# Retention attention: keys and values of a pair regrouped over two PSUM banks and two engines

**Profiler page.** How to read it: one execution, slowest core, us unless ns; L and a number is a source line. 1 busy time by engine, 2 the same in 40 slices (tenths; PEclk the granted TensorE clock), 3 DMA queues, 4 the chain that set the end, 5 groups by cost and what they waited for, 6 DMA issues and landing times.

```text
span 613.8 us, 15487 instructions
## 1 busy us (share of the span) xinstructions
PE 442.0 (72%) x4017; PEld 392.9 (64%) x4018; DVE 333.7 (54%) x1584; ACT 275.3 (45%) x956; POOL 264.9 (43%) x277
## 2 busy tenths in 40 slices
PE   3772004999999997377677778774099999999920
PEld 2561004999999997255555556553099999999910
DVE  5777001444444443378888888875434444444438
ACT  4551002666666665134333333322066666666610
POOL 1777772455554455000224342436434445555420
PEclk9999999999999999578988988896589999999975
DMA  8912111222222221211111110101212222222247
GB/s 255 318 55 90 57 53 45 67 65 68 64 67 67 69 64 32 85 35 36 33 57 54 54 53 19 34 23 56 80 50 66 64 66 68 63 67 66 62 182 235
DMA packets 48758, 46.73 MB, mean 76 GB/s; under 512 B 8269, under 2 KB 39538, under 8 KB 48720
## 3 DMA queue, kind: packets, MB, share of 16 engines
q1 hardware_dynamic: 39648, 28.80, 16.7%
q0 software_dynamic: 8640, 17.06, 8.5%
q10 hardware_dynamic: 432, 0.42, 0.2%
HBM read 26.03 MB, written 21.14 MB: 77 GB/s over the span
## 4 chain that ended last, share of the span: by engine, by line
PE 53%; DVE 15%; POOL 11%; issue 10%; DMA 4%; ACT 4%; SPq 0%; DVEq 0%; POOLq 0%; ACTq 0%
PE bank L1001 22%; PE bank L1011 20%; POOL slot_rows L405 11%; DVE x_rows L804 4%; DVE weights L817 3%; PE scores L991 3%; PE scores L1060 3%; PE bank L930 2%; DVE stats L555 2%; ACT q_pair L503 1%; ACT sent L448 1%; DMA got<-slot_rows 1%; PE bank L1048 1%; DVE v_padded L822 1%; DMA slot_rows<-sent,place_i 1%
## 5 line engine op out<-in xcount | busy, mean ns | idle before, releaser
L413 POOL DMA_INDIRECT pick_rows<-result,target_i x142 | 139.5, 983 | 158.7 <-DVE target_i L762 144.6
L485 ACT ACTIVATE hidden_t<-bank,w_now 128x128 f32<-128x128 f32 x568 | 161.9, 368 | 94.1 <-PE bank L1001 94.1
L405 POOL DMA_INDIRECT slot_rows<-sent,place_i x128 | 123.8, 967 | 162.0 <-DVE place_i L635 127.8
L1001 PE MATMUL bank<-got_t,w_now 128*128 128x128 f32 x1136 | 155.7, 281 | 1.6
L1011 PE MATMUL bank<-w,hidden_t 128*128 x1136 | 150.8, 276 | 0.8 <-ACT hidden_t L485 0.8
L1001 PEld LDWEIGHTS bank<-got_t,w_now 128*128 128x128 f32 x1136 | 141.3, 196 | 7.7 <-issue 7.7
L1011 PEld LDWEIGHTS bank<-w,hidden_t 128*128 128x128 f32 x1136 | 139.0, 193 | 1.2 <-issue 1.2
L770 DVE TENSOR_TENSOR result<-bank,bias 128x128 f32<-128x128 f32 x142 | 41.5, 292 | 102.6 <-PE bank L1011 102.6
L991 PE MATMUL scores<-consts,got 128*128 128x128 f32 x142 | 39.8, 280 | 66.6 <-DMA got<-slot_rows 66.6
L753 DVE SCALAR_TENSOR_TENSOR target<-got,tile_expert 128x1 int32<-128x1 uint32 x142 | 30.4, 214 | 92.8 <-DMA got<-slot_rows 46.0
L745 DVE COPY w_now<-w 128x516 f32 x142 | 61.6, 434 | 10.3 <-ACT hidden_t L485 7.8
(11 more groups left out here) (103 smaller groups left out, 476.3 us busy)
## 6 DMA issues: line engine op xcount, KB each, us to landing
got<-slot_rows SPq DMA_DIRECT2D x142, 66.0 KB, 1.8
w<-in_W SPq DMA_DIRECT2D x16, 256.0 KB
back<-pick_rows SPq DMA_DIRECT2D x16, 256.0 KB, 2.7
w<-pick_rows SPq DMA_DIRECT2D x8, 512.0 KB, 6.8
pick_rows<-result,target_i POOLq DMA_INDIRECT x142, 2.3
slot_rows<-sent,place_i POOLq DMA_INDIRECT x128, 2.3
out_rows<-x_rows SPq DMA_DIRECT2D x8, 256.0 KB, 2.8
slot_rows<-zero_rows SPq DMA_DIRECT2D x16, 66.0 KB, 1.9
```

The source lines that it names most:

```text
L405: nc.gpsimd.indirect_dma_start(out=slot_rows, out_offset=bass.IndirectOffsetOnAxis(ap=place_i[:, n:n + 1].bitcast(U32), axis=0), in_=sent[ ...
L413: nc.gpsimd.indirect_dma_start(out=pick_rows, out_offset=bass.IndirectOffsetOnAxis(ap=target_i[:, j.slot(4):j.slot(4) + 1].bitcast(U32), a ...
L485: last = nc.scalar.activation(hidden_t[:, u, c * TILE:(c + 1) * TILE], ps_hidden_t[u][:, c * TILE:(c + 1) * TILE], ACT.Relu, bias=w1_now[: ...
L1001: last = nc.tensor.matmul(ps_hidden_t[u][:, c * TILE:(c + 1) * TILE], w1_now[:, u, c * TILE:(c + 1) * TILE], got_t[:, u, :], start=True, s ...
```

**Starting point.**

| | before |
|---|---|
| time, median of 3 runs | 617.65 us |
| profiled execution | 615.65 us, span 613.8 us |
| granted TensorE clock, mean | 0.913 |
| PE busy | 442.0 us (72%) |
| VectorE (DVE) busy | 333.7 us (54%) |
| ScalarE (ACT) busy | 275.3 us (45%) |
| attention stage, first to last query projection | 254.3 to 403.8 us |

**Task.**

```python
x = x + 0.5 * ffn(layernorm(x))          # top-2 of 8 experts, 128 -> 512 -> 128, relu
x = x + attention(layernorm(x))          # 8 heads of 16
x = x + 0.5 * ffn(layernorm(x))

def attention(h):
    q, k, v = heads(h @ Wq) * 16 ** -0.5, heads(h @ Wk), heads(h @ Wv)
    # per chunk of 64 tokens, S the state carried from chunk to chunk
    attn  = (q @ k.T) * D                # D[i, j] = gamma ** (i - j) for i >= j, else 0
    o     = attn @ v + (q * decay_q) @ S
    S     = decay_s * S + (k * decay_k).T @ v
    return o @ Wo
```

**Change tried.** The keys move to `bank4`, beside the queries, and ScalarE copies them after it has placed the queries. The second half's values move to `bank5`, beside the first half's keys and values, and one VectorE copy takes both halves' values; it waits for the projections alone. The decayed queries (`q_later`) wait for the key copy of ScalarE. The state product goes to `bank5` and no longer waits for `q_later`; the wait is put ahead of the next pair's projection.

```diff
@@ ScalarE, place_queries
                 last.then_inc(att["q_ready"], 1)
+                nc.scalar.activation(k_t[:, u, :], bank4[:, SEQ_LEN:2 * SEQ_LEN], ACT.Copy).then_inc(att["k_ready"], 1)
@@ VectorE
-            def copy_values(b, c, ps):
-                return nc.vector.tensor_copy(v_heads(b.slot(2), c), ps.rearrange("p (h e) -> p h e", h=HEADS))
-
             def copy_keys_values(b):
 
                 u = b.slot(2)
                 wait_step(dve, att["kv_ps"], b)
 
-                wait_step(dve, att["scores_ps"], b.after(-2))
-                nc.vector.tensor_copy(k_t[:, u, :], bank5[:, 0:SEQ_LEN]).then_inc(att["k_ready"], 1)
                 wait_step(dve, att["o_ps"], b.after(-2))
-                nc.vector.tensor_tensor(k_first[:, u, :], bank5[:, SEQ_LEN:SEQ_LEN + D], const["key_decay"], ALU.mult)
-                copy_values(b, 0, bank5[:, SEQ_LEN + D:SEQ_LEN + 2 * D])
-
-                wait_step(dve, att["q_ready"], b)
-                copy_values(b, 1, bank4[:, SEQ_LEN:SEQ_LEN + D]).then_inc(att["kv_ready"], 1)
+                nc.vector.tensor_tensor(k_first[:, u, :], bank5[:, 0:D], const["key_decay"], ALU.mult)
+                nc.vector.tensor_copy(v_padded[:, u, :, :].rearrange("p c (h s) -> p (c h) s", s=QUADRANT)
+                                      [:, :, 0:HEAD_DIM],
+                                      bank5[:, D:3 * D].rearrange("p (i e) -> p i e", e=HEAD_DIM))\
+                  .then_inc(att["kv_ready"], 1)
+
+                wait_step(dve, att["k_ready"], b)
                 nc.vector.tensor_tensor(q_later[:, u, :], bank4[:, TILE:SEQ_LEN], const["query_decay"], ALU.mult)\
                   .then_inc(att["q_later_ready"], 1)
 
             def mask_state(b):
                 wait_step(dve, att["state_ps"], b)
-                nc.vector.tensor_tensor(state[:, b.slot(2), :], bank4[:, SEQ_LEN + D:], const["same_head"], ALU.mult)\
+                nc.vector.tensor_tensor(state[:, b.slot(2), :], bank5[:, 3 * D:], const["same_head"], ALU.mult)\
                   .then_inc(att["state_ready"], 1)
@@ TensorE, project and make_state
                 wait_step(pe, att["state_ready"], b.after(-1))
                 xt = norm_t[:, 0, u, :]
+                wait_step(pe, att["q_later_ready"], b.after(-1))
                 nc.tensor.matmul(bank4[:, 0:SEQ_LEN], w_q[:, :], xt, start=True, stop=True)
-                nc.tensor.matmul(bank4[:, SEQ_LEN:SEQ_LEN + D], xt[:, TILE:SEQ_LEN], w_kv[:, D:2 * D], start=True, stop=True)\
+                nc.tensor.matmul(bank4[:, SEQ_LEN:2 * SEQ_LEN], w_kv[:, 0:D], xt, start=True, stop=True)\
                   .then_inc(att["qk_ps"], 1)
-                nc.tensor.matmul(bank5[:, 0:SEQ_LEN], w_kv[:, 0:D], xt, start=True, stop=True)
-                nc.tensor.matmul(bank5[:, SEQ_LEN:SEQ_LEN + 2 * D], xt[:, 0:TILE], w_kv[:, :], start=True, stop=True)\
+                nc.tensor.matmul(bank5[:, 0:2 * D], xt[:, 0:TILE], w_kv[:, :], start=True, stop=True)
+                nc.tensor.matmul(bank5[:, 2 * D:3 * D], xt[:, TILE:SEQ_LEN], w_kv[:, D:2 * D], start=True, stop=True)\
                   .then_inc(att["kv_ps"], 1)
 
             def make_state(b):
                 u = b.slot(2)
                 wait_step(pe, att["kv_ready"], b)
-                wait_step(pe, att["q_later_ready"], b)
-                nc.tensor.matmul(bank4[:, SEQ_LEN + D:], k_first[:, u, :], v_heads(u, 0), start=True, stop=True)\
+                nc.tensor.matmul(bank5[:, 3 * D:], k_first[:, u, :], v_heads(u, 0), start=True, stop=True)\
                   .then_inc(att["state_ps"], 1)
```

**Estimate beforehand.** It took the attention stage's loop of VectorE and ScalarE, which TensorE joins only by the scores, as the bound. Terms -4.7 + 1.0 - 0.5 = -4.2 us took 617.65 to 613.4 us, 8 times in 10 within 611.3 to 616.2.

**Effect.** The kernel now needs 0.92% less time.

| | before | after |
|---|---|---|
| time, median of 4 runs | 617.46 us | 610.65 us (609.83 to 611.54) |
| ratio | | 0.9908, 95% interval 0.9889 to 0.9927 |
| span of the profiled execution | 613.8 us | 608.4 us |
| granted TensorE clock, mean | 0.913 | 0.862 |
| VectorE busy | 333.7 us | 328.3 us |

The account below looks back on a forecast made before the run.

Parts of the forecast that it names:

- The wait for the scores goes, 4.7 us: Attention stage: VectorE's wait for TensorE's scores, in nine steps, goes entirely, taking 4.7 us off.
- The scores end 1.4 us earlier: TensorE in the step shown: state product starts near 365.8, not 367.21; scores end about 1.4 us earlier, 0.52 us needed.
- VectorE's key copy is worth nothing in most steps: VectorE in the attention steps: removing its key copy brings nothing in most, as it waits for the queries right after.
- ScalarE's key copy costs 0.06 us a step, 1.0 us in all: Between queries and decayed queries: the added copy delays the latter 0.06 us a step, about 1 us in 16 steps.
- The way to a slower kernel: Key copy delays decayed queries by 0.37 us a step: 5.9 us lost against 4.7 won, about 619 us; slower: chance 0.07.
- The first steps win 0.5 us: First steps, where VectorE waits for projections: one key copy and one copy's fixed part leave the path, 0.5 us in all.

**Why the prediction was right, and where its terms were off.**

The main cause is what was forecast. In the attention stage each engine goes through the 16 pairs (one sequence each) in steps, its instructions in a fixed order. Before, TensorE's state product waited for decayed queries that VectorE could make only after ScalarE had placed the queries; router, ranks and scores stood behind it, and in eight of the twelve middle steps (from the third pair to the fifteenth), and in the last, VectorE then waited for the scores. Released by the values alone, the product starts earlier and the wait goes. Putting that single wait back into the changed kernel gave 615.85 us against 615.95 us before, no gain; the early product alone, in the kernel before and without the regrouped keys and values, gave 609.14 us.

One condition the forecast did not have: in the middle steps the late product cost time only where TensorE's clock was low behind it. In the eight steps the scores took 1.84 to 2.09 us; in the other four they took 1.15 us, VectorE did not wait, and in three of these four the product had been held back just as long (1.45 us). With the early product the scores took 1.15 us in every middle step.

- *The wait for the scores goes, 4.7 us.* The mechanism was right, the size too small. Steps with the wait took 10.35 us in the mean, the later ones without it 9.75 us: 0.60 us each, where the trace records a mean idle time of 0.51 us. Without a wait VectorE starts its next instruction 0.08 us before the last one ends (the weights at 368.25 us, the maxima until 368.33 us), and the idle record leaves that overlap out. Eight steps are 4.80 us. In the last step the wait stayed, 0.66 us before and after, but the step became 0.64 us shorter because the chain on TensorE starts 0.65 us earlier after the second half's weights (2.94 us, where it was 3.59). How much that step wins hangs on where the clock was low, so its size is luck: with the early product alone it won 1.51 us, and with the wait put back into the changed kernel it took 10.45 us, where it was 8.86 us before. Together 5.44 us.
- *The scores end 1.4 us earlier.* It was 2.8 us in the step compared (4.45 us after the start of the second half's weights, where it was 7.26 us). The forecast kept TensorE's durations. But the product and what follows now run at the full clock: the scores took 1.15 us where they took 2.09 us, the router 0.61 us where it took 1.06 us. Of the 2.8 us the earlier start of the product is 1.5 us (2.07 us after the weights instead of 3.59) and the faster work 1.3 us (2.38 us from the start of the product to the end of the scores instead of 3.67). The recorded wait was 0.52 us, so by these rows, as an estimate, either alone would have been enough, and the larger lead changed nothing in the sum.
- *VectorE's key copy is worth nothing in most steps.* Right. Leaving it out of the kernel before, from the third pair on, gave 616.12 us against 615.95 us, and VectorE's wait for the queries from ScalarE grew from 12.2 to 16.5 us.
- *ScalarE's key copy costs 0.06 us a step, 1.0 us in all.* Right in a step, too large in the sum: the decayed queries start 0.31 us after the queries, where it was 0.25 us, and the steps last 9.82 us, where those without a wait for the scores took 9.75 us. Over the twelve middle steps it came to 0.6 us (117.43 us, against 121.62 less 4.80 us), as the first of them were a little shorter. The way to a slower kernel, a delay by the copy's whole 0.37 us, did not come about, because the copy took the place of VectorE's copy of the second half's values between queries and decayed queries.
- *The first steps win 0.5 us.* Too small: 1.04 us. In the first two, VectorE starts when the projections land, and needs 0.53 and 0.54 us from there to the decayed queries instead of 0.93 and 0.94 us: 0.4 us in each, where 0.5 us was given for all. In the second the projections also took 3.03 us instead of 3.36 us, as the clock rose in their midst. With the state product's wait put back into the changed kernel the two steps kept this gain (16.0 us from the first query projection to the second pair's weights, 17.1 us before), and with the early product alone they took 17.1 us. So it belongs to the regrouped copies and not to the early product.

The sum by the traces: -4.80 - 0.64 + 0.61 - 1.04 = -5.87 us, against -4.2 forecast and -5.7 measured (0.92% of 617.65 us). The two profiled executions differ by 5.36 us (615.65 and 610.29 us): the attention stage began 0.94 us later in the second, and 0.43 us was won behind its last step. What missed is the size of three terms: the price of the waits (4.7 us forecast, 5.44 measured), the gain of the first steps (0.5 and 1.04 us) and the price of the key copy (1.0 and 0.6 us). The median of 610.65 us lies 0.65 us under the range of 611.3 to 616.2; by the ratio to the kernel before, which gives 612.0 us, it lies inside.

What stays open is why the eight steps were the slow ones, and why TensorE's clock stayed up behind the early product: what sets where it falls was not tried.

**What to carry to other kernels.**

When an engine works through its instructions in a fixed order, a wait on an early, small one (here one product of a few tenths of a us) delays everything behind it: group PSUM by what each reader waits for, so that such an instruction is released by its own operands alone. Before work is taken off a busy engine, see what ends its next wait; a copy ahead of a wait for another engine was worth nothing, and one inside the loop of two engines cost time in every step: moving ScalarE's key copy behind VectorE's decayed queries took 0.27 us off a step and gave 605.48 us, where the changed kernel took 610.65 us. Count a wait at the difference between steps with it and steps without it, not at the idle time recorded.

**What the runs showed of the hardware.**

The slow stretch of TensorE's clock did not go away; it moved. Busy time by stretch in one step, first of the kernel before (ahead of the state product, then from the product to the scores), then of the kernel after around the same work (363.5 to 366.6 us) and around the next projections (us; busy us and instructions of PE, PEld, DVE, ACT, POOL; granted clock; DMA share; GB/s):

```profile
362.00:367.00 5.00, 3.22 (x48) 2.25 (x48) 4.00 (x19) 2.41 (x8) 3.64 (x4) 1.00 0.14 44
367.00:371.00 4.00, 3.79 (x31) 2.93 (x32) 3.04 (x18) 1.08 (x3) 0.23 (x1) 0.57 0.05 17
```

```profile
363.50:366.60 3.10, 2.92 (x38) 2.31 (x34) 1.86 (x7) 1.41 (x5) 1.24 (x2) 1.00 0.14 45
366.60:369.60 3.00, 0.85 (x4) 0.40 (x4) 2.63 (x16) 1.46 (x5) 0.00 (x0) 0.95 0.00 0
369.60:373.00 3.40, 3.35 (x14) 2.67 (x18) 2.92 (x14) 0.89 (x5) 2.30 (x3) 0.54 0.10 32
```

Before, TensorE idled 1.45 us ahead of the state product, and the clock was granted at 0.57 in the stretch that follows, near the lower level of 1.2 GHz, just where VectorE waits for the result. After, TensorE runs through this work at 2.4 GHz, idles 1.73 us ahead of the transposes, and then makes the projections at 0.54. The price there is a wait of VectorE for them, from the timeline of the kernel after, 360 to 373 us:

```profile
372.96 0.29 DVE L828 TENSOR_TENSOR k_first<-bank,consts 128x128 f32<-128x128 f32 x1 [0.41 <-PE bank L1040]
```

It costs nothing, as VectorE would have waited for ScalarE right after: the step that starts at 368.25 us is followed by the next at 378.07 us, 9.82 us later, and the one before, whose projections ran at the full clock (the query projection in 0.70 us instead of 1.22), took 9.83 us. That is why all these steps have one length after the change, while before it the length depended on the clock. The Trainium skill's page "TensorE: Matmul & The Clock Gate", in "Part 1: The HAM clock gate", knows two levels for a single core's matmuls, 1.2 and 2.4 GHz, and says that the default state is the throttled one, which activity releases; in the step shown the slow stretches stand behind TensorE's longest idle times, 1.45 and 1.73 us, which agrees. But an idle time of 1.45 us ahead of the product was not always followed by one: in three middle steps of the kernel before the scores behind it took 1.15 us.
